# Three semaphores for the small weights and new order tables in a fused token, state-space and expert kernel

### What is the reference?

```python
q, k, v = proj(Wq, bq), proj(Wk, bk), proj(Wv, bv)
ek, ew = exp(k), exp(w_bias * local_mask)
y = sigmoid(q) * einsum('ts,nsd->ntd', ew, ek * v) / einsum('ts,nsd->ntd', ew, ek)
h = layernorm(y @ out_w + out_b + flatten(x)) * ln_g + ln_b
h = concatenate([h, txt], axis=1)
# state-space layer on layernorm(h), 16 states for each of 512 channels
xc = silu(causal_conv4(x @ W_in[:, :512]));  z = x @ W_in[:, 512:]
dt, Bm, Cm = split(xc @ W_x);  delta = softplus(dt @ W_dt + b_dt)
s = s * exp(delta * A) + (delta * xc) * Bm;  y = sum(s * Cm) + xc * D
h = h + layernorm(x + (y * silu(z)) @ W_out) * gamma + beta
# expert layer, twice: 8 experts, dense, weighted by the routed combine weights
for _ in range(2):
    zn = rmsnorm(z, norm_w)
    z = z + sum_e combine[:, e] * (silu(zn @ w1[e].T) @ w2[e].T)
...
```

### Which lines change?

The 13 small weights fall into three groups, each with its own semaphore, and each first user waits for its group alone. The first item's text is loaded between the first group and the second. The tables of all five engines, in `START` and in `PERIOD`, hold the same stages as before in another order. The diff, with the first lines of the tables of `START` for SyncE, VectorE and GpSimd, and the table of `PERIOD` for ScalarE:

```diff
 START = {
     "SP": """
-        w1_load.0 w2_plain.1 w1_load.1 w2_plain.3 w1_load.2 w1_load.3 w1_load.4 txt_load w1_load.5 w1_load.6
-        w2_plain.5 w2_load.0 w1_load.7 w2_load.2 c_rows x_load+ w2_plain.7 w2_load.4 w2_load.6 c_load.0
-        w1_again.0 w1_again.1 w1_again.2 w1_again.3 c_load.1 c_load.2 w1_again.4 w1_again.5 c_load.3 c_load.4
-        c_load.5 c_load.6 w1_again.6 txt_load+ c_load.7 w1_again.7 w2_again.0 c_load.8 w2_again.2 c_load.9
...
+        w1_load.0 w1_load.1 w1_load.2 w2_plain.1 w2_plain.3 w2_plain.5 w2_plain.7 txt_load+ w1_load.3 w1_load.4
+        w1_load.5 x_load+ w1_load.6 w1_load.7 w2_load.0 w2_load.2 w1_again.0 w2_load.4 w2_load.6 c_rows c_load.0
+        c_load.1 w1_again.1 w1_again.2 c_load.2 w1_again.3 c_load.3 w1_again.4 w1_again.5 c_load.4 w1_again.6
+        c_load.5 c_load.6 w1_again.7 c_load.7 w2_again.0 w2_again.2 c_load.8 c_load.9 c_load.10 w2_again.4
...
     """,
...
     "DVE": """
-        mask tok_kv.0 w1_max.0 tok_kv.1 tok_kv.2 tok_kv.3 w1_max.1 w1_max.2 tok_y.0 tok_y.1 w1_max.3 tok_stats
-        tok_norm w1_max.4 tok_x2 w1_max.5 conv.0 w1_max.6 conv.1 w1_max.7 conv.2 conv.3 w2_max.0 w1_top bc xb.0
-        xb.1 xb.2 xb.3 w2_max.2 ope w2_max.4 pick w1_scale del w2_max.6 db.0.0 w2_top scan.0.0 db.0.1 scan.0.1
-        db.1.0 scan.1.0 db.1.1 scan.1.1 db.2.0 scan.2.0 db.2.1 scan.2.1 db.3.0 scan.3.0 db.3.1 scan.3.1 db.4.0
-        w2_scale scan.4.0 db.4.1 scan.4.1 db.5.0 scan.5.0 db.5.1 scan.5.1 db.6.0 tok_kv.0+ scan.6.0 db.6.1
...
+        mask tok_kv.0 tok_kv.1 tok_kv.2 tok_kv.3 pick tok_y.0 tok_y.1 w1_max.0 w1_max.1 w1_max.2 tok_stats
+        tok_norm w1_max.3 tok_x2 w1_max.4 w1_max.5 w1_max.6 conv.0 conv.1 w2_max.0 conv.2 conv.3 w2_max.2
+        w1_max.7 w1_top bc xb.0 xb.1 xb.2 xb.3 w2_max.4 ope del w2_max.6 w1_scale w2_top db.0.0 scan.0.0
+        w2_scale db.0.1 scan.0.1 db.1.0 scan.1.0 db.1.1 scan.1.1 db.2.0 scan.2.0 db.2.1 scan.2.1 db.3.0 scan.3.0
+        db.3.1 scan.3.1 db.4.0 scan.4.0 db.4.1 scan.4.1 db.5.0 tok_kv.0+ scan.5.0 db.5.1 scan.5.1 tok_kv.1+
...
     """,
     "POOL": """
-        pow1 pow2 w1_scale w1_low.0 c_times.0 w1_low.1 w1_low.2 c_times.1 w2_scale c_times.2 w1_low.3 c_times.3
-        c_times.4 w1_low.4 c_times.5 w1_low.5 c_times.6 w1_low.6 c_times.7 w1_low.7 beta c_times.8 c_times.9
...
+        pow1 pow2 beta w1_scale w2_scale c_times.0 w1_low.0 c_times.1 w1_low.1 w1_low.2 c_times.2 w1_low.3
+        c_times.3 c_times.4 w1_low.4 c_times.5 w1_low.5 w1_low.6 c_times.6 w2_low.0 c_times.7 c_times.8 w2_low.2
...
     """,
 }
 PERIOD = {
...
     "ACT": """
-        decay.4- decay.5- silu.5.0-- silu.5.1-- sz.3- silu.5.2-- decay.6- silu.5.3-- silu.6.0-- silu.6.1--
-        hi.6.0-- silu.6.2-- silu.6.3-- hi.6.1-- tok_exp.0 decay.7- decay.8- tok_exp.1 silu.7.0-- silu.7.1--
-        tok_exp.2 silu.7.2-- silu.7.3-- decay.9- decay.10- square.0-- tok_exp.3 square.1-- square.2-- high.1--
-        decay.11- silu.8.0-- silu.8.1-- silu.8.2-- hi.8.0-- silu.8.3-- silu.9.0-- hi.8.1-- silu.9.1-- silu.9.2--
-        silu.9.3-- ytt lg_exp.1-- decay.12- silu.10.0-- silu.10.1-- decay.13- silu.10.2-- hi.10.0-- silu.10.3--
-        hi.10.1-- silu.11.0-- silu.11.1-- silu.11.2-- silu.11.3-- silu.12.0-- silu.12.1-- x2t.0 silu.12.2--
-        decay.14- silu.12.3-- hi.12.0-- hi.12.1-- decay.15- silu.13.0-- silu.13.1-- x2t.1 silu.13.2--
-        silu.13.3-- tap.0 tap.1 tap.2 silu.14.0-- silu.14.1-- u.0 silu.14.2-- silu.14.3-- hi.14.0-- hi.14.1--
-        u.1 u.2 tap.3 u.3 dt silu.15.0-- silu.15.1-- silu.15.2-- abs.0 abs.1 silu.15.3-- high.0- abs.2 abs.3 ex
-        silu.0.0- silu.0.1- hi.0.0- ln silu.0.2- silu.0.3- hi.0.1- y_init silu.1.0- silu.1.1- silu.1.2-
-        silu.1.3- lg_exp.0- decay.0 decay.1 silu.2.0- silu.2.1- hi.2.0- silu.2.2- silu.2.3- hi.2.1- sz.0 decay.2
-        silu.3.0- silu.3.1- decay.3 silu.3.2- silu.3.3- silu.4.0- silu.4.1- hi.4.0- silu.4.2- silu.4.3- sz.1
-        hi.4.1- sz.2
+        silu.4.2-- silu.4.3-- hi.4.1-- sz.2- decay.4- decay.5- silu.5.0-- silu.5.1-- sz.3- silu.5.2-- silu.5.3--
+        decay.6- silu.6.0-- silu.6.1-- hi.6.0-- silu.6.2-- silu.6.3-- hi.6.1-- tok_exp.0 decay.7- decay.8-
+        silu.7.0-- silu.7.1-- tok_exp.1 silu.7.2-- silu.7.3-- tok_exp.2 decay.9- square.0-- decay.10- tok_exp.3
+        square.1-- square.2-- high.1-- decay.11- lg_exp.1-- silu.8.0-- silu.8.1-- hi.8.0-- silu.8.2-- silu.8.3--
+        hi.8.1-- silu.9.0-- silu.9.1-- silu.9.2-- silu.9.3-- silu.10.0-- silu.10.1-- silu.10.2-- silu.10.3-- ytt
+        decay.12- decay.13- hi.10.0-- hi.10.1-- decay.14- silu.11.0-- silu.11.1-- silu.11.2-- silu.11.3--
+        silu.12.0-- silu.12.1-- hi.12.0-- silu.12.2-- silu.12.3-- hi.12.1-- x2t.0 decay.15- x2t.1 silu.13.0--
+        silu.13.1-- silu.13.2-- silu.13.3-- tap.0 tap.1 silu.14.0-- silu.14.1-- tap.2 tap.3 hi.14.0--
+        silu.14.2-- silu.14.3-- hi.14.1-- u.0 u.1 u.2 u.3 dt abs.0 silu.15.0-- silu.15.1-- silu.15.2-- abs.1
+        silu.15.3-- high.0- abs.2 abs.3 ex silu.0.0- ln silu.0.1- hi.0.0- silu.0.2- y_init silu.0.3- hi.0.1-
+        silu.1.0- silu.1.1- silu.1.2- silu.1.3- lg_exp.0- decay.0 silu.2.0- silu.2.1- hi.2.0- silu.2.2- sz.0
+        silu.2.3- hi.2.1- decay.1 decay.2 silu.3.0- silu.3.1- sz.1 silu.3.2- silu.3.3- decay.3 silu.4.0-
+        silu.4.1- hi.4.0-
     """,
...
 }
@@ -325,7 +327,8 @@
             return ap.rearrange("p m t -> p (m t)")
 
 
-        tokens_in, early_in, weights_in, w2_in = sem("tokens_in"), sem("early_in"), sem("weights_in"), sem("w2_in")
+        tokens_in, early_in, w2_in = sem("tokens_in"), sem("early_in"), sem("w2_in")
+        weights_in = [sem(f"weights_in{n}") for n in range(3)]
         set_up, masked, prepared, ew_made, a_exped, a_made, picked, y_in_psum = (sem(n) for n in (
             "set_up", "masked", "prepared", "ew_made", "a_exped", "a_made", "picked", "y_in_psum"))
         x_in, c_out = sem("x_in"), sem("c_out")
@@ -367,10 +370,9 @@
 
         TOKENS = [(X[0:F, :, :], x[0]), (WQ[:, :], w_qkv)]
         EARLY = [(MASK, mask_t), (EWT[:, :, :], w_bias_t)]
-        LATER = [(IDENT[:, :], ident), (OW[:, :, :], out_w), (WRES[:, :, :], w_res), (ROW[:, :, :], rows),
-                 (WIN[:, :, :], w_in), (CHAN[:, :, :], chan), (WX[:, :, :], w_x), (WDT[:, :], w_dt),
-                 (PICKF[:, :], pick), (WRF[:, :, :], w_route), (NW[:, :], norm_w), (WOUT[:, :, :], w_out),
-                 (LOWER[:, :], lower)]
+        LATER = [[(IDENT[:, :], ident), (OW[:, :, :], out_w), (WRES[:, :, :], w_res), (ROW[:, :, :], rows)],
+                 [(WIN[:, :, :], w_in), (CHAN[:, :, :], chan), (WX[:, :, :], w_x), (WDT[:, :], w_dt), (PICKF[:, :], pick)],
+                 [(WRF[:, :, :], w_route), (NW[:, :], norm_w), (WOUT[:, :, :], w_out), (LOWER[:, :], lower)]]
 
         STAGED = {"w1_load": 0, "w2_load": E, "w1_again": E + E // 2, "w2_again": 2 * E + E // 2}
 
@@ -378,7 +380,8 @@
 
             return W2[:, e].rearrange("p f d -> p (f d)").bitcast(F16).rearrange("p (a f d) -> p a f d", a=2, f=FB)
 
-        ALL_TOKENS, ALL_EARLY, ALL_LATER = 16 * len(TOKENS), 16 * len(EARLY), 16 * len(LATER)
+        ALL_TOKENS, ALL_EARLY = 16 * len(TOKENS), 16 * len(EARLY)
+        ALL_LATER = [16 * len(group) for group in LATER]
 
         block = ctx.enter_context(nc.Block())
 
@@ -388,13 +391,16 @@
                 sp.dma_start(dst, src).then_inc(tokens_in, 16)
             for dst, src in EARLY:
                 sp.dma_start(dst, src).then_inc(early_in, 16)
-            for dst, src in LATER:
-                sp.dma_start(dst, src).then_inc(weights_in, 16)
+            for group, loaded in zip(LATER, weights_in):
+                for dst, src in group:
+                    sp.dma_start(dst, src).then_inc(loaded, 16)
+                if loaded is weights_in[0]:
+                    sp.dma_start(H1[:, 0, LB, :], txt[0]).then_inc(txt_in[0], 16)
             for stage, k, i in order("SP"):
                 if stage == "x_load" and i:
                     sp.wait_ge(out_projected, i)
                     sp.dma_start(X[0:F, :, :], x[i]).then_inc(x_in, 16)
-                elif stage == "txt_load":
+                elif stage == "txt_load" and i:
                     if i >= 2:
                         sp.wait_ge(h2_added, i - 1)
                     sp.dma_start(H1[:, i % 2, LB, :], txt[i]).then_inc(txt_in[i % 2], 16)
@@ -465,7 +471,7 @@
                         mm = matmul(mix_out_of(i, tb), EWT[:, s, tb * P:(tb + 1) * P], EK[:, s, :], s, LB)
                     mm.then_inc(mixed, 1)
                 elif stage == "turn_mixed":
-                    pe.wait_ge(weights_in, ALL_LATER)
+                    pe.wait_ge(weights_in[0], ALL_LATER[0])
                     pe.wait_ge(yt_made, LB * i + LB)
                     for kb in range(KB):
                         for tb in range(LB):
@@ -499,6 +505,8 @@
                         pe.wait_ge(conv_made, M * i + m - 1)
                     elif m == 0 and i:
                         pe.wait_ge(db_made, 2 * S * i)
+                    elif m == 0:
```

(94 more changed lines are left out.)

36 lines of the change are left out of this document (15 added, 21 removed).

### What does the profiler show before the change?

How to read it: one execution, slowest core, us unless ns; L and a number is a source line. 1 busy time by engine, 2 the same in 40 slices (tenths; PEclk the granted TensorE clock), 3 DMA queues, 4 the chain that set the end, 5 groups by cost and what they waited for, 6 DMA issues and landing times. The chain is left out here.

```text
span 1750.7 us, 24213 instructions
## 1 busy us (share of the span) xinstructions
PE 1542.9 (88%) x8688; PEld 1082.4 (62%) x8688; DVE 1396.8 (80%) x2149; ACT 1116.2 (64%) x1749; POOL 819.8 (47%) x475
## 2 busy tenths in 40 slices
...
GB/s 208 123 62 97 17 11 74 124 95 58 20 139 118 82 17 87 136 89 43 41 135 102 81 26 96 134 91 24 63 126 106 64 20 118 132 86 10 1 1 10
DMA packets 45140, 134.12 MB, mean 77 GB/s; under 512 B 5578, under 2 KB 26572, under 8 KB 44892
## 3 DMA queue, kind: packets, MB, share of 16 engines
...
## 5 line engine op out<-in xcount | busy, mean ns | idle before, releaser
L441 PE MATMUL YP<-W,HH 128*128 128x256 f16 (+1 forms) x3840 | 640.6, 320 | 40.8 <-DVE Z L1061 32.8
L441 PEld LDWEIGHTS YP<-W,HH 128*128 128x128 f16 (+1 forms) x3840 | 518.7, 138 | 142.1 <-issue 52.3
L441 PE MATMUL HP<-ZNT,W 128*128 128x384 f16 x3072 | 540.7, 329 | 20.4 <-DVE ZNT L995 8.5
L936 DVE TENSOR_TENSOR_SCAN ST<-DA,MP 128x768 f32<-128x768 f32 x256 | 447.6, 1749 | 34.5 <-DMA U<-ST 10.8
L1132 POOL TENSOR_TENSOR ST<-ST,CB 128x1536 f32<-128x1536 f32 x120 | 426.8, 3557 | 82.4 <-DVE ST L936 74.8
L1171 POOL TENSOR_TENSOR HH<-HF,HH 128x768 f16<-128x768 f32 x128 | 216.8, 1710 | 499.5 <-DVE HF L1014 499.5
L441 PEld LDWEIGHTS HP<-ZNT,W 128*128 128x128 f16 x3072 | 296.9, 98 | 241.1 <-ACT HH L735 17.5
L709 ACT ACTIVATE DA<-DEL,CHAN 128x383 f32<-128x383 f32 x512 | 269.2, 602 | 32.6 <-DVE ST L936 31.8
L923 DVE TENSOR_TENSOR MP<-DU,MP 128x768 f32<-128x768 f32 x256 | 245.2, 958 | 43.1 <-PE MP L441 30.7
L735 ACT ACTIVATE HH<-HP,UNSCALE 128x384 f32<-128x384 f32 x256 | 143.4, 578 | 189.7 <-PE HP L441 167.8
L1061 DVE SCALAR_TENSOR_TENSOR Z<-YP,COMB,Z 128x256 f32<-128x256 f32 x384 | 175.1, 474 | 99.5 <-PE YP L441 98.3
...
## 6 DMA issues: line engine op xcount, KB each, us to landing
...
CB<-rows_c SPq DMA_DIRECT2D x128, 192.0 KB, 3.1
...
```

The costliest lines, as they stand in the source:

```text
L441: return nc.tensor.matmul(out_, lhsT, rhs, start=(k == 0), stop=(k == n - 1))
L936: v.tensor_tensor_scan(wide(ST[:, s % RING, own, :]), wide(DA[:, n % DAS, own, :]), DB, 0.0, ALU.mult, ALU.add).then_inc(scanned, 1)
```

### What were the times without the change?

| | |
|---|---|
| time, median of 3 runs | 1753.84 us (1750.72 to 1758.47) |
| the profiled execution: time, span | 1752.59 us, 1750.7 us |
| TensorE (PE) busy | 1542.9 us, 88% |
| VectorE (DVE) busy | 1396.8 us, 80% |
| ScalarE (ACT) busy | 1116.2 us, 64% |
| GpSimd (POOL) busy | 819.8 us, 47% |
| DMA | 134.12 MB, mean 77 GB/s |
| first and last store of an item issued | 459.4 us, 1747.7 us |

### What was expected?

The prediction took a serial chain with no engine full to bound the start, and TensorE to bound the kernel from about 290 us on. Its sum was 1753.8 - 7.8 - 8 = 1738 us, range 1722 to 1753 us.

### What happened to the run time?

New time over old: 0.9863, so faster.

| | before | after |
|---|---|---|
| time, median of 6 runs | 1753.24 us (1750.72 to 1758.47) | 1730.37 us (1727.34 to 1733.23) |
| ratio to before, 95% interval | | 0.9863 (0.984 to 0.9885) |
| span of the profiled execution | 1750.7 us | 1725.5 us |
| PE busy | 1542.9 us | 1523.3 us |
| ACT busy, instructions | 1116.2 us, 1749 | 1088.6 us, 1720 |

A forecast was written before the change was run, and what follows sets the result against it.

The forecast's parts named there:

- The token products come earlier: First item's last token projection on VectorE: maxima moved behind the products, last product ending near 10.7 instead of 18.5 us, 7.8 us.
- The three semaphores let the first transpose follow without waiting for later weights: Start of the kernel: the transpose needs only the first group of weights and need not wait for later groups; no number.
- The reduction of the second expert weights' maximum leaves the chain ahead of the third multiply by C: GpSimd, third multiply at 115.75 us: at most about 12 us, part returning as a VectorE wait for the reduction, counted 8 us.
- the two terms: Before the first item's feed-forward work: 7.8 us from earlier token products and 8 us from the earlier reduction on GpSimd.
- The other moves in START: Stretch before the first item's feed-forward work: the prediction named two stalls there and counted nothing for any further move.
- the two stalls: First stretch: VectorE's token products waiting until 17.84 us, and GpSimd's third multiply by C starting only at 115.75 us.
- The new order in the periods: Seven later periods: no clear shift of TensorE's waits, counted as nothing, uncertain by about 2 us a period.
- ScalarE's table switches: ScalarE in the later periods: about one table switch fewer in a period, counted as nothing.

### Why the prediction held within its range, and where its steps missed

The main cause of the measured 22.9 us is the order of the stages in the START table. With that table alone, and the old order in the periods, the kernel took 1730.21 us (ratio 0.9851); with the new period table alone it took 1755.61 us (ratio 0.9998). The prediction of 1738 us, with a range of 1722 to 1753 us, holds the measured 1730.37 us, but the measured time lies 7.6 us under the sum, which is a third of the gain.

- **The token products come earlier, counted 7.8 us: right.** The products of the first item's token layer waited on VectorE behind a maximum of an expert weight whose data came by DMA at 16.70 us. With the maxima moved behind the products alone, the kernel took 1743.12 us, 0.9942 of before, 7 to 14 us less; the first rows of C left 7.8 us earlier.
- **The three semaphores let the first transpose follow without waiting for later weights: wrong, though it carried no number.** In the changed kernel the transpose starts at 20.25 us. With one semaphore put back into it, all small weights have landed at 15.62 us, and it took 1729.19 us, against 1730.37 us with three. The transpose waited for VectorE's products, not for weights.
- **The reduction of the second expert weights' maximum leaves the chain ahead of the third multiply by C, counted 8 us of at most 12: right in kind, its size uncertain.** Moved alone, it made that multiply start at 109.62 us instead of 115.75 us and the scan of the first item 10.1 us shorter, and the kernel took 1750.73 us, 1.4 to 7.7 us less. Together with the token products it gave 1740.14 us, 17.2 us less by the ratio, against the 15.8 us that the two terms added up to. The prediction said that part comes back as a wait of VectorE, and it does, through TensorE. With the reduction moved alone the first multiply starts at 95.60 us instead of 90.17 us, and VectorE waits 6.63 us for a broadcast of B where it waited 2.10 us before, while its wait of 8.73 us behind the third multiply is gone. In the changed kernel the first multiply starts at 82.70 us, 1.6 us after VectorE ended that scan step (79.35 + 1.75 us), and the wait for the broadcast is 3.90 us.
- **The other moves in START, left out of the sum without a reason: the step that was mis-sized.** The prediction took the two stalls for all that START could give. With both moved the kernel was at 1740.14 us and with the whole table at 1730.21 us, 9.9 us lower; no execution of the one is as fast as the slowest of the other, though the intervals of the two ratios just overlap. In the traces the difference lies in the scan of the first item (156.4 us with both moves, 153.7 us with the whole table) and in the first period (200.9 us and 194.2 us, where two waits of VectorE for TensorE, 9.5 us together, are gone). The prediction looked at single waits of some 8 to 14 us and not at the sum of VectorE's idle time in the scan of the first item. That sum is 34.6 us before (166.4 us less 131.8 us busy), 24.4 us with both moves, 20.6 us with the new START table alone and 16.9 us with the whole change (153.4 us less 136.5 us). Which of the other moves brings the rest stays open.
- **The new order in the periods, counted as nothing: right in the sum by luck and wrong in the picture.** The prediction saw no clear shift of TensorE's waits. The new order saves 7.6 us over the five middle periods, and the drain is 8.3 us longer; the two happen to cancel. With the new period table alone the kernel took 1755.61 us against 1755.96 us before. In the drain TensorE waits longer for VectorE at two places, 9.4 us more together. The same two waits are 11.1 and 5.1 us with the new period table alone, and 4.1 and 2.6 us, as before, with the new START table alone, so they come with the period table. That the missing work of a following item lets them show is my reading and was not tested. The waits of TensorE from 1401 us on in the kernel before, and from 1368 us on after (releaser, us in total, times, longest):

```profile
PE HP L566 <- DVE ZN L984: 4.1, 2, 3.2
...
PE MP L553 <- DVE SZ L954: 2.6, 1, 2.6
```

```profile
PE HP L576 <- DVE ZN L994: 11.0, 2, 7.8
...
PE MP L563 <- DVE SZ L964: 5.1, 1, 5.1
```

- **ScalarE's table switches, put at one fewer a period: they are four loads fewer.** A period has 24 loads of an activation table instead of 28, and the whole kernel 29 fewer, each 1.283 us. ScalarE's busy time falls by 27.6 us and the time does not follow: the new period table alone has 28 loads fewer, and the kernel took 1755.61 us against 1755.96 us. The Trainium skill, ScalarE: Activation LUTs, in the section on what a table load costs, gives 1283 ns for the load; the traces agree, with 1283 ns in every group.
